# A post-norm decoder layer on one core: cross-attention outputs in one block per batch, two stages' self-attention outputs in one block, and two reorderings

### What does this kernel compute?

```python
def reference(x, ctx_2048, itok_Bx1_68_817, L0_attn_ln_gamma, L0_attn_ln_beta, L0_attn_Wq, L0_attn_Wk, L0_attn_Wv, L0_attn_Wo, L0_xattn_b, L0_ffn_router_w, L0_ffn_gate_w, L0_ffn_up_w, L0_ffn_down_w):
...
        x = (latents - mu) * jax.lax.rsqrt(var + 1e-05) * ln_gamma + ln_beta
...
        scores = jnp.einsum('bhqd,bhkd->bhqk', q * scale, k * scale)
        weights = jax.nn.softmax(scores.astype(jnp.float32), axis=-1).astype(scores.dtype)
        out = jnp.einsum('bhqk,bhkd->bhqd', weights, v)
        out = out.transpose(0, 2, 1, 3).reshape(b, s, HEADS * DIM_HEAD)
        return out @ Wo
...
        Q = _split_heads(query, NUM_HEADS) * dh ** (-0.5)
        Kh = _split_heads(k_mem, NUM_HEADS)
        Vh = _split_heads(v_mem, NUM_HEADS)
        logits = jnp.einsum('bhqd,bhkd->bhqk', Q, Kh) + b
        valid = (jnp.arange(S)[None, :] < seq_len[:, 0:1]).astype(jnp.float32)
        logits = logits + MASK_VALUE * (1.0 - valid)[:, None, None, :]
        weights = jax.nn.softmax(logits, axis=-1)
        out = jnp.einsum('bhqk,bhkd->bhqd', weights, Vh)
...
        for e in range(E):
            w_e = jnp.sum(topk_prob * (topk_idx == e), axis=-1)
            g = jax.nn.silu(flat @ gate_w[e].T)
            u = flat @ up_w[e].T
            y = g * u @ down_w[e].T
            out = out + w_e[:, None] * y
...
    x = _layernorm(x + _L0_attn_ref(x, L0_attn_ln_gamma, L0_attn_ln_beta, L0_attn_Wq, L0_attn_Wk, L0_attn_Wv, L0_attn_Wo), axis=-1)
    x = _layernorm(x + _L0_xattn_ref(ctx_2048, x, L0_xattn_b, itok_Bx1_68_817), axis=-1)
    x = _layernorm(x + _L0_ffn_ref(x, L0_ffn_router_w, L0_ffn_gate_w, L0_ffn_up_w, L0_ffn_down_w), axis=-1)
    return x
```

### What does the change do?

The four units of a batch's cross outputs are issued in one block at the step at which the last of them stood, from one of two buffers of E32 that hold a whole batch each (in place of four buffers of one unit), and they come behind the step's `st` products. The outputs of two self-attention stages are issued in one block at every fourth step (steps 6, 10, ... 34). The second cross scores of a step stand ahead of the projection and of the late transposes, and their maxima on VectorE ahead of the late items. On SyncE's queue the maxima rows of a step stand ahead of the queries, keys and down weights. On VectorE the residual sum and statistics of a batch stand sooner in the steps before 33.

```diff
--- before.py
+++ after.py
@@ -58,8 +58,7 @@
 SX_STEP = lambda x: X_STEP(x // UG) + SX_AT[x % UG]
 MX_STEP = lambda b: SX_STEP(UB * b + UB - 1) + 1
 ST_STEP = lambda m: X_STEP(m // UG) + ST_AT(m // UG)[m % UG]
-PX_STEP = lambda m: ST_STEP(m) + 2
-PXS_STEP = lambda b: PX_STEP(UB * b + UB - 1)
+PXS_STEP = lambda b: ST_STEP(UB * b + UB - 1) + 2
 X2_STEP = lambda b: PXS_STEP(b) + 3
 RT_STEP = lambda g: X2_STEP(GB * g + 1) + 1
 XV_STEP = lambda g: UG * g + Y_STEP(0) + 3
@@ -85,8 +84,10 @@
     return [n // 2 - 1] if n % 2 == 0 and 0 <= n // 2 - 1 < NS else []
 
 
-def output_stage(n):
-    return [(n - PV_LAG) // 2] if n % 2 == 0 and 0 <= n - PV_LAG < NU else []
+def output_stages(n):
+
+    k = (n - PV_LAG) // 2
+    return [k - 1, k] if n % 4 == 2 and 0 <= k < NS else []
 
 
 NORM_STEP = (None, 1, 7, 10)
@@ -124,14 +125,14 @@
         out += early_items(n)
         out += [("sx", x) for x in xs[:1]]
         out += [("t", t) for t in t_products(n)]
-        out += [("o", k) for k in output_stage(n)]
+        out += [("o", k) for k in output_stages(n)]
         out += [("v", k) for k in value_stage(n)]
         out += [("pt", n - PT_LAG)] if 0 <= n - PT_LAG < NU else []
         out += setup_items(n)
         out += [("st", m) for m in range(NU) if ST_STEP(m) == n]
+        out += [("sx", x) for x in xs[1:]]
         out += [("pj", p) for p in range(2 * NG) if PJ_STEP(p) == n]
         out += late_items(n)
-        out += [("sx", x) for x in xs[1:]]
         out += [("dn", n - F0 - 1)] if 0 <= n - F0 - 1 < NF else []
     return out
 
@@ -191,7 +192,7 @@
         KP = at("KP", 36, [P, 2, H, GP], BF16)
         XHAT = at("XHAT", 52, [P, B, D])
         XTF = at("XTF", 56, [D, NTOK])
-        E32 = at("E32", 52, [P, 4, HU * P])
+        E32 = [at("E32a", 52, [P, UB, HU * P]), at("E32b", 76, [P, UB, HU * P])]
 
         OT = at("OT", 60, [P, 2, UB * P])
         XV = at("XV", 67.5, [P, B, H, VC])
@@ -400,6 +401,13 @@
             for n in range(STEPS):
                 if n == 9:
                     fixed_rows()
+                for b in range(B):
+                    if MX_STEP(b) == n:
+
+                        sp.wait_ge(s["mt_done"], b + 1)
+                        c = slice(b % GB * P, (b % GB + 1) * P)
+                        for p in range(PARTS):
+                            sp.dma_start(QP[KMAX + p:KMAX + p + 1, b // GB % 2, :, c], MXT[0:H, b % 2, p, :]).then_inc(m_in[b], 16)
                 for g in range(NG):
                     if Q_STEP(g) + 2 == n:
                         queries_in(g)
@@ -412,13 +420,6 @@
                     for done, count in (("wql_done", 1), ("wkl_done", 1), ("wqk_low", 4)):
                         sp.wait_ge(s[done], count)
                     sp.dma_start(WD[:, :, :, :], down_w).then_inc(s["wd_in"], 16)
-                for b in range(B):
-                    if MX_STEP(b) == n:
-
-                        sp.wait_ge(s["mt_done"], b + 1)
-                        c = slice(b % GB * P, (b % GB + 1) * P)
-                        for p in range(PARTS):
-                            sp.dma_start(QP[KMAX + p:KMAX + p + 1, b // GB % 2, :, c], MXT[0:H, b % 2, p, :]).then_inc(m_in[b], 16)
                 for g in range(NG):
                     if Q_STEP(g) + 1 == n:
                         queries(g)
@@ -674,9 +675,10 @@
                     if ST_STEP(m) == n:
 
                         act.wait_ge(s["st_full"], m + 1)
-                        if m >= 4:
-                            act.wait_ge(s["px_full"], m - 3)
-                        a.activation(E32[:, m % 4, :], shared("st", m)[:, :], ACT.Exp).then_inc(s["e32_done"], 1)
+                        b, u = divmod(m, UB)
+                        if b >= 2:
+                            act.wait_ge(s["px_full"], b - 1)
+                        a.activation(E32[b % 2][:, u, :], shared("st", m)[:, :], ACT.Exp).then_inc(s["e32_done"], 1)
                 for kind, i in late_items(n):
                     if kind == "qt":
                         act.wait_ge(s["qt_full"], i + 1)
@@ -692,7 +694,7 @@
                 for b in range(B):
                     if PXS_STEP(b) == n:
 
-                        act.wait_ge(s["px_full"], UB * b + UB)
+                        act.wait_ge(s["px_full"], b + 1)
                         if b >= 2:
                             act.wait_ge(s["ot_full"], b - 1)
                         if b == 0:
@@ -858,7 +860,7 @@
                 for t in t_products(n):
                     if t % 2:
                         keys_full(t // 2)
-                for k in output_stage(n):
+                for k in output_stages(n):
 
                     dve.wait_ge(s["pv_full"], k + 1)
                     if k >= UB:
@@ -909,9 +911,21 @@
                     v.tensor_copy(PTs[:, k % 4, :], shared("pt", k)[:, :]).then_inc(s["pt_done"], 1)
                 if n < F0:
                     small_items(n)
+                for b in range(B):
+                    if PXS_STEP(b) + 1 == n and n < F0:
+
+                        dve.wait_ge(s["num_done"], b + 1)
+                        link(v.tensor_tensor(Y2[:, b % 2, :].rearrange("q (h d) -> q h d", h=H),
+                                             NUM[:, :].rearrange("q (h d) -> q h d", h=H),
+                                             X1[:, b, :].rearrange("q (d h) -> q h d", h=H), ALU.add))
+                        link(v.bn_stats(TST[:, :], Y2[:, b % 2, :]))
+                        link(v.bn_aggr(TMV[:, b % 2, :], TST[:, :]))
+                        v.tensor_scalar(TVE[:, b % 2:b % 2 + 1], TMV[:, b % 2, 1:2], EPS, None, ALU.add).then_inc(s["var_ready"], 1)
                 for kind, i in setup_items(n):
                     if kind == "rt":
                         route(i, 0)
+                for x in xs[1:]:
+                    scores_max(x)
                 for kind, i in late_items(n):
                     if kind == "qt":
                         dve.wait_ge(s["qh_done"], i + 1)
@@ -925,8 +939,6 @@
                         c = slice(half * P, (half + 1) * P)
                         v.tensor_tensor(X2Tl[:, grp, c], shared("x2t", i)[:, 0:P], X2Th[:, grp, c].bitcast(F32),
                                         ALU.subtract).then_inc(s["x2l_done"], 1)
-                for x in xs[1:]:
-                    scores_max(x)
                 for grp in range(NG):
                     if RT_STEP(grp) + 1 == n:
                         route(grp, 1)
@@ -967,7 +979,7 @@
                         v.tensor_scalar(X2[:, b, :], Y2[:, b % 2, :], TMV[:, b % 2, 0:1], TRS[:, b % 2:b % 2 + 1],
                                         ALU.subtract, ALU.mult).then_inc(s["x2_normed"], 1)
                 for b in range(B):
-                    if PXS_STEP(b) + 1 == n:
+                    if PXS_STEP(b) + 1 == n and n >= F0:
 
                         dve.wait_ge(s["num_done"], b + 1)
                         link(v.tensor_tensor(Y2[:, b % 2, :].rearrange("q (h d) -> q h d", h=H),
@@ -1158,6 +1170,21 @@
                     ins = mm(to[:, j * P:(j + 1) * P], QP[0:KMAX, grp % 2, h, c], KP[0:KMAX, grp % 2, h, c], start=True, stop=True)
                 ins.then_inc(s["sx_full"], 1)
 
+            def cross_outputs(b):
+
+                pe.wait_ge(s["e32_done"], UB * b + UB)
+                pe.wait_ge(s["vparts_ready"], b // GB + 1)
+                if b:
+                    pe.wait_ge(s["px_read"], b)
+                else:
+                    pe.wait_ge(s["consts"], 1)
+                    pe.wait_ge(s["px_zero"], 1)
+                for u in range(UB):
+                    for j in range(HU):
+                        to = bank[PX_BANK][32 * j:32 * j + VC, u * P:(u + 1) * P]
+                        ins = mm(to, XV[:, b, HU * u + j, :], E32[b % 2][:, u, j * P:(j + 1) * P], start=True, stop=True)
+                ins.then_inc(s["px_full"], 1)
+
             def expert_in(f, gu):
 
                 grp, e = divmod(f, E)
@@ -1232,29 +1259,16 @@
                             ins = mm(to[:, j * P:(j + 1) * P], KP[0:KALL, grp % 2, h, c], QP[0:KALL, grp % 2, h, c],
                                      start=True, stop=True)
                         ins.then_inc(s["st_full"], 1)
-                    if PX_STEP(m) == n:
-
-                        b, u = divmod(m, UB)
-                        pe.wait_ge(s["e32_done"], m + 1)
-                        if u == 0:
-                            pe.wait_ge(s["vparts_ready"], b // GB + 1)
-                            if b:
-                                pe.wait_ge(s["px_read"], b)
-                            else:
-                                pe.wait_ge(s["consts"], 1)
-                                pe.wait_ge(s["px_zero"], 1)
-                        for j in range(HU):
-                            h = HU * u + j
-                            to = bank[PX_BANK][32 * j:32 * j + VC, u * P:(u + 1) * P]
-                            ins = mm(to, XV[:, b, h, :], E32[:, m % 4, j * P:(j + 1) * P], start=True, stop=True)
```

(8 more changed lines are left out.)

### What does the profiler show before the change?

One profiled execution on the slowest core, in us unless ns is written; L12 is line 12 of the kernel. 1 busy time (PEld: TensorE's weight loads), 2 busy tenths in 40 slices (PEclk: granted clock), 3 DMA queues, 4 the chain that ended last, 5 costly groups with the idle time before them and its releaser, 6 DMA issues.

```text
span 245.7 us, 6467 instructions
## 1 busy us (share of the span) xinstructions
PE 225.0 (92%) x2360; PEld 203.0 (83%) x2360; DVE 180.9 (74%) x473; ACT 135.5 (55%) x467; POOL 109.7 (45%) x160
## 2 busy tenths in 40 slices
PE   6889999999989899998778998999999999999991
PEld 6778888989979788887567887998898988999991
DVE  2488777797677976666984798865899567868864
ACT  3479467667565576781555432564544665444550
POOL 2566598557935375323453012441134322422433
PEclk9999999999999999999999999999999999999997
DMA  5994020368620033040033030330000000000000
GB/s 152 337 424 201 26 74 22 98 138 249 150 68 3 0 102 98 4 93 9 1 94 104 3 95 9 102 100 0 3 3 25 5 0 3 1 24 0 0 25 23
DMA packets 17704, 17.61 MB, mean 72 GB/s; under 512 B 3262, under 2 KB 16072, under 8 KB 16712
## 3 DMA queue, kind: packets, MB, share of 16 engines
q1 hardware_dynamic: 16808, 16.66, 23.0%
q10 hardware_dynamic: 864, 0.53, 0.9%
HBM read 11.69 MB, written 5.25 MB: 69 GB/s over the span
## 4 chain that ended last, share of the span: by engine, by line
PE 52%; DVE 16%; DMA 14%; SPq 4%; issue 4%; POOL 4%; ACT 3%; POOLq 0%; ACTq 0%; DVEq 0%
PE bank L1272 9%; PE bank L1027 6%; PE bank L1028 6%; PE bank L1029 5%; DMA q_rows<-QT 5%; PE bank L1033 4%; DMA QP<-q_rows 4%; PE bank L1077 4%; PE bank L1116 4%; DMA QP<-MXT 3%; SPq L421 3%; PE bank L1249 3%; PE bank L1103 3%; DVE NMX L826 2%; ACT EX L653 2%
## 5 line engine op out<-in xcount | busy, mean ns | idle before, releaser
L653 ACT ACTIVATE EX<-bank,NMX 128x128 f32<-128x128 f32 x128 | 45.7, 369 | 39.0 <-DVE NMX L848 39.0
L512 POOL TENSOR_TENSOR EX<-EX,RCP 128x512 f32<-128x512 f32 x32 | 33.4, 1043 | 35.4 <-DVE RCP L948 35.2
L631 ACT ACTIVATE SG<-bank 128x512 f32<-128x512 f32 x32 | 19.1, 597 | 37.4 <-PE bank L1029 37.3
L1272 PE MATMUL bank<-WD,HT 128*128 128x128 f32 x256 | 35.1, 280 | 0.6 <-DVE HT L902 0.3
L523 POOL TENSOR_TENSOR Z<-WY,Z 128x256 f32<-128x256 f32 x27 | 19.7, 729 | 34.0 <-ACT WY L646 34.0
L874 DVE SCALAR_TENSOR_TENSOR SG<-SG,bank 128x512 f32<-128x512 f32 x32 | 21.9, 683 | 15.9 <-ACT SG L631 15.8
L1272 PEld LDWEIGHTS bank<-WD,HT 128*128 128x128 f32 x256 | 31.2, 191 | 1.9 <-issue 1.2
L909 DVE COPY PTs<-bank 128x512 f32<-128x512 f32 x32 | 22.0, 688 | 12.8 <-PE bank L1033 12.8
L826 DVE TENSOR_REDUCE NMX<-bank 128x4 f32<-128x512 f32 x32 | 21.8, 682 | 6.7 <-PE bank L1158 6.6
L653 ACT ACTIVATION_READ_ACCUMULATOR EX<-bank,NMX 128x1 f32 x128 | 26.5, 207 | 0.0
L679 ACT ACTIVATE E<-bank 128x512 f32<-128x512 f32 x32 | 17.5, 593 | 13.0 <-PE bank L1232 12.9
(11 more groups left out here) (160 smaller groups left out, 594.6 us busy)
## 6 DMA issues: line engine op xcount, KB each, us to landing
k_rows<-KT SPq DMA_DIRECT2D x12, 192.0 KB, 4.0
KP<-k_rows SPq DMA_DIRECT2D x4, 576.0 KB
q_rows<-QT SPq DMA_DIRECT2D x12, 192.0 KB, 2.5
QP<-q_rows SPq DMA_DIRECT2D x4, 576.0 KB
RAWG<-in_L_ffn_gate_w SPq DMA_DIRECT2D x1, 1024.0 KB, 8.3
RAWU<-in_L_ffn_up_w SPq DMA_DIRECT2D x1, 1024.0 KB, 10.8
WD<-in_L_ffn_down_w SPq DMA_DIRECT2D x1, 1024.0 KB, 10.4
WV<-in_L_attn_Wv SPq DMA_DIRECT2D x1, 512.0 KB, 7.2
```

The lines of the kernel that those rows point to most:

```text
L512: g.tensor_tensor(e, e, RCP[:, n % 4, :, None].broadcast_to([P, HU, P]), ALU.mult).then_inc(s["p_norm"], 1)
L653: ins = a.activation(EX[:, n % 3, j * P:(j + 1) * P], bank[S_BANK[n % 3]][:, j * P:(j + 1) * P], ACT.Exp, bias=NMX[:, n % 4, j:j + 1], acc ...
L1272: ins = mm(to[:, h2 * D:(h2 + 1) * D], HT[:, f % 2, i, h2 * P:(h2 + 1) * P], WD[:, e, i, :], start=i == 0, stop=i == 1)
```

### How fast was the old version?

| what | before |
|---|---|
| time, median of 3 | 247.53 us |
| the profiled execution: time, span | 247.48 us, 245.7 us |
| TensorE busy | 225.0 us (92%) |
| VectorE, ScalarE, GpSimd busy | 180.9, 135.5, 109.7 us |
| granted TensorE clock, mean | 0.994 |
| TensorE busy in 0 to 62, 62 to 129, 129 to 169, 169 to 211, 211 to 246 us | 62.00, 60.31, 37.63, 41.50, 29.15 us |
| VectorE busy in the same stretches | 44.33, 50.35, 28.52, 32.87, 24.81 us |
| starts of neighbouring 256-column matmuls of one block | 0.12 us apart |
| TensorE idle for the normalised X (L883) | 3.3 us, 4 times, the longest 1.5 |
| TensorE idle for the queries' rows in QP | 1.2 us, 2 times |

### What happened to the run time?

Slower: a run takes 1.4% more time than it did.

The changed kernel takes 251.12 us (median of 6 runs, 249.18 to 251.8) against 247.56 us for the kernel before beside it: a ratio of 1.0138, 95% interval 1.011 to 1.0166. It is slower by 3.6 us where 3.7 us less were forecast.

What follows compares the result with a forecast made beforehand. The prediction took TensorE to set the pace from 62 us on, at full clock. Its terms, 2.1 + 1.6 + 1.0 - 1.0 = 3.7 us saved, gave 243.8 us, range 241.2 to 246.6.

Steps and rivals of the forecast that it cites:

- 2.1 us for the cross outputs: Cross-output blocks on TensorE: 256 records in 8 blocks in place of 18, 10 x 0.21, about 2.1 us saved.
- 1.6 us for the outputs of two stages: Self-attention outputs on TensorE: 16 blocks become 8, each saving about 0.2 us, 1.6 us, part of it ahead of 62 us.
- late VectorE work: Later cross-output copies and two 0.60 us O copies ahead of the PTs copy delay the transposes: about 1 us back.
- the term for the waits: TensorE waits less for batch 3's maxima rows and, through earlier second cross scores, for normalised X: together about 1 us saved.
- 0.8 us off: Batch 3's maxima rows no longer behind the large query transfer: most of the 0.8 us behind one wait goes.
- What comes off TensorE reaches the end, unless it comes back as waits: From 62 us on TensorE sets the pace, so time taken off its own order of work should shorten the kernel.
- strongest way to slower: Doubled output block empties two shared banks; VectorE late 0.6 us or more at each of eight steps: 249 us; slower 0.08.
- The second cross scores ahead of the projection: VectorE takes its maximum, then the sum of Y, up to 2 us sooner at two steps; TensorE waits 3.3 us behind that.

### Why was the prediction wrong?

The prediction took TensorE for the pace from 62 us on, counted what the change takes off TensorE's own order (2.1 us for the cross outputs, 1.6 us for the outputs of two stages, 1.0 us of waits), put 1.0 us of late VectorE work against it, and came to 243.8 us. The kernel took 251.12 us.

- **The step that failed is the term for the waits, 1.0 us off; the main cause of the loss is a part of the change that this term priced as a pure gain, the new order on SyncE's queue.** The prediction looked at the step of batch 3, where the maxima rows pass the large queries' transfer. It did not look at the other steps that the same move reorders. At the step of batch 4 it puts the keys of group 3 behind a wait for maxima. They leave at 154.5 us instead of 143.2, run into the queries' round trip, and the maxima rows of batch 5 leave at 162.8 us instead of 161.2. TensorE waits 3.74 us for them (0.35 before) and then has 4.8 us at a granted clock of 0.50. With only the keys put back ahead of the maxima rows the kernel took 244.81 us, 0.9906 of the kernel before (0.9871 to 0.994); with only this queue order put into the kernel before that one took 250.33 us, 1.0139 (1.0098 to 1.018).
- **At batch 3 the new order did pay, though not as 0.8 us off.** The wait of 0.83 us for the maxima rows of batch 3 is gone, but a wait of 2.10 us for the queries' rows of group 2 stands near its place, with a clock of 0.57 in the 4 us behind it. With all of the old order put back the rows of batch 3 cost a wait of 3.17 us and the kernel took 246.36 us (0.9985), against 0.9906 with only the keys put back.
- **"What comes off TensorE reaches the end, unless it comes back as waits" failed through its condition.** TensorE was 1.2 us ahead when it reached the maxima rows of batch 5, and those landed at their own time. From there to the next expert unit it lost 3.8 us: 1.65 us because the rows came later, 1.2 us of lead that became waiting, and 1.0 us of products at the lower clock. The wait that stood in the page before at 0.35 us was the sign that a transfer was already last there. Merging the cross outputs added to the wait: 16 records that filled 0.56 us in front of it in the kernel before came behind it.
- **The clock was left out of the sum.** From expert unit 8 to 9 the changed kernel needed 5.45 us (170.33 to 175.78) and the one before 3.26, 2.2 us more. About 0.44 us of this is the merged block of cross outputs, 32 records where 16 stood (0.99 against 0.55 us at full clock). The rest, about 1.75 us, and the 1.0 us ahead of unit 8 are the lower clock: 2.7 us in all, an estimate from these rows. The Trainium skill, "TensorE: Matmul & The Clock Gate", section "What's actually happening", says that the throttled state is the default and that activity releases it. By that a wait can cost more than its length, and the trace agrees: 3.6 us idle, then 0.50.
- **The transfer slowed by its neighbour.** The median time from issue to landing of the queries' outward transfers between 140 and 175 us was 4.8 us in the changed kernel, 2.6 us before, and 2.4 us with the keys put back; the round trip took 6.8, 5.4 and 3.9 us. The Trainium skill, "DMA: Bandwidth & Descriptors", section "Queues, rings and completion order", says that each DMA engine consumes the descriptors of a queue in ring order; the 4.8 us behind the keys' 576 KB fit that. In the kernel before one of the three outward transfers took 4.3 us without the keys near it; why stays open.
- **The outputs of two stages: the saving on TensorE is there, nothing reaches the end.** Two blocks in one save 0.33 us a pair (0.2 were forecast for each of eight), but the transposes of units 12, 16 and 24 start within 0.2 us of their old times, so the saved time became waiting; what sets the pace there was not tested. Alone on the kernel before this part was even slower, 1.0111 (1.0057 to 1.0164), 249.56 us. That the prediction named 249 us for its strongest way to slower is luck: that way, a VectorE late by 0.6 us at each of eight steps, is not what the trace shows, since the delays (0.60, 0.15, 0.33 and 0.39 us) do not add up from step to step. What slows it stays open; its slower executions had a lower mean clock. The 1.0 us that was put against the gains for late VectorE work was not isolated by any run.
- **The cross outputs: right in size on TensorE, no measurable worth.** The one boundary measured gave 0.19 us (0.2 were forecast), yet issuing the units apart again changed nothing (0.9893 against 0.9898). Part of the saving went into the wait for the queries of group 2, which was 1.27 us with the units apart and 1.85 us with them merged, with the clock at 0.59 instead of 1.00 in the 4 us behind it.
- **The second cross scores ahead of the projection: the waits shrank as forecast, their worth was not measured alone.** The forecast was that VectorE takes its maximum and the sum of Y sooner. The transposes of unit 26 start 2.9 us sooner than before, and TensorE's idle time for the normalised X fell from 3.3 to 1.9 us. That this order, with the residual sum that VectorE also does sooner, gives what is left of the gain is likely, as the two merged blocks gave nothing.

With the keys put back the kernel comes near the forecast (244.81 against 243.8 us), but that does not confirm the sum: its largest terms, 2.1 and 1.6 us for the merged blocks, brought nothing where each was tested by itself.

### What carries over to other kernels?

A move on an in-order queue has to be read at every step at which both parties stand, above all where the moved transfer has a wait of its own: everything behind it inherits that wait, so a transfer that is ready early belongs ahead of one that is ready late. Before a saving on the busiest engine is counted, find the next transfer that it must wait for and that transfer's issue time; a saving ahead of it buys nothing, and it can lengthen the idle time enough to lower the clock. Work that is free to move can fill such a wait when it stands in front of it; in a larger block behind it, it leaves the wait longer, and here the two ways took the same time (0.9893 of the kernel before with the blocks apart, 0.9898 with them merged).

### What did the hardware show that was not expected?

- Waits of under 2 us already cost clock. TensorE's idle times of 0.83, 1.27 and 1.58 us near 133 to 135 us left it at 1.00; behind 1.79 us it was 0.64 over the next 4.8 us, behind 1.85, 1.97 and 2.10 us 0.59, 0.57 and 0.57 over the next 4 us, and behind 3.17 and 3.74 us 0.50 over the next 5 and 4.8 us.
- With only the queue order changed, two waits of 0.77 and 1.04 us around 126 us were followed by a clock of 0.79 in 125 to 130 us, while the kernel before, with waits of 0.76 and 1.03 us at the same place, kept 1.00. So the same idle times can go either way: the length of the waits alone does not tell the clock. The six runs of the changed kernel spread over 249.2 to 251.8 us with mean clocks from 0.988 down to 0.977.
